# Expert outputs scattered to their tokens in a fused vision-tower kernel

## The edit

Each row scattered into `expert_in` gets four more numbers: its token, the code of its first expert, and its two weights. Stage B works out from them which of the two choices a row is and to which row of `expert_out` (by choice, then by token) it belongs, multiplies the output by its weight, and scatters it there with two indirect DMAs a block on GpSimd. Rows that pad a block go to a spare area. Stage C then reads two contiguous pieces an item and adds them. The row-number arithmetic between stages A and B is gone. The loops of stage B are written out on all engines.

```diff
-        expert_in = nc.dram_tensor("expert_in", (E * REGION + BLK, D), F32, kind="Internal").ap()
-        expert_out = nc.dram_tensor("expert_out", (NB * BLK, D), F32, kind="Internal").ap()
+        expert_in = nc.dram_tensor("expert_in", (E * REGION + BLK, RW), F32, kind="Internal").ap()
+        expert_out = nc.dram_tensor("expert_out", (3 * tokens + 2 * BLK, D), F32, kind="Internal").ap()
...
+                    pool.tensor_scalar(rows[z.s][:, :, TOKEN], C("token")[0:G, :], float((2 * z.n + z.s) * T), None,
+                                       ALU.add).then_inc(token_ready, 1)
...
+                    hold(pool, route_step, z.upto(ROUTE, ROUTE))
...
-            def store(b):
-                hold(sp, rows_out_ready[b.s], b.k + 1)
-                sp.dma_start(expert_out[bass.DynSlice(b.n * BLK, BLK), :].rearrange("(p c) d -> p (c d)", c=CB),
-                             rows_out[b.s][:].rearrange("p c d -> p (c d)")).then_inc(block_stored[b.s], 16)
...
-            with sp.Fori(1, GROUPS) as i:
+            for i in range(1, GROUPS):
                 for q in range(BR):
-                    store(Block(i - 1, q))
                     load(Block(i, q))
...
+        def b_pool(pool):
+            def store(b):
+                hold(pool, dest_ready[b.s], b.k + 1)
+                hold(pool, rows_out_ready[b.s], b.k + 1)
+                for c in range(CB):
+                    pool.indirect_dma_start(
+                        out=expert_out[:, :], out_offset=bass.IndirectOffsetOnAxis(ap=dest[b.s][:, c:c + 1], axis=0),
+                        in_=rows_out[b.s][:, c, :], in_offset=None).then_inc(block_stored[b.s], 16)
...
                 if not b.first():
-                    pe.wait_ge(rows_out_ready[b.s], b.k)
+                    pe.wait_ge(sums_ready[b.s], b.k)
...
-            with pe.Fori(1, GROUPS - 1) as i:
+            for i in range(1, GROUPS - 1):
...
+            def shares(b):
+                expert = w_blk[b.q][:, WCOLS - 1:WCOLS]
+                first_pick = rows_in[b.q][:, :, FIRST]
+                v.wait_ge(r_landed[b.q], 16 * b.i + 16)
+                v.wait_ge(w_landed[b.q], 16 * b.i + 16)
+                v.tensor_scalar(second[b.s][:], first_pick, expert, float(tokens), ALU.not_equal, ALU.mult
+                                ).then_inc(share_step[b.s], 1)
+                v.scalar_tensor_tensor(out=share0[b.s][:], in0=first_pick, scalar=expert, in1=rows_in[b.q][:, :, W0],
+                                       op0=ALU.is_equal, op1=ALU.mult).then_inc(share_step[b.s], 1)
+                v.scalar_tensor_tensor(out=share1[b.s][:], in0=first_pick, scalar=expert, in1=rows_in[b.q][:, :, W1],
+                                       op0=ALU.not_equal, op1=ALU.mult).then_inc(share_step[b.s], 1)
...
+                if not b.first():
+                    v.wait_ge(block_stored[b.s], 16 * CB * b.k)
+                v.wait_ge(share_step[b.s], 4 * b.k + 3)
+                v.tensor_tensor(share[b.s][:], share0[b.s][:], share1[b.s][:], ALU.add).then_inc(share_step[b.s], 1)
+                v.tensor_tensor(dest[b.s][:], rows_in[b.q][:, :, TOKEN], second[b.s][:], ALU.add
+                                ).then_inc(dest_ready[b.s], 1)
...
             def block(b, final=False):
                 if not final:
                     take_in(following(b))
+                shares(b)
                 v.wait_ge(y_done[b.s], b.k + 1)
-                if not b.first():
-                    v.wait_ge(block_stored[b.s], 16 * b.k)
-                v.tensor_tensor(rows_out[b.s][:], YB[b.s].rearrange("p (c d) -> p c d", c=CB),
-                                w_blk[b.q][:, WCOLS - D:WCOLS].unsqueeze(1).to_broadcast([128, CB, D]), ALU.add
-                                ).then_inc(rows_out_ready[b.s], 1)
+                v.tensor_tensor(sums_y[b.s][:], YB[b.s].rearrange("p (c d) -> p c d", c=CB),
+                                w_blk[b.q][:, WCOLS - 1 - D:WCOLS - 1].unsqueeze(1).to_broadcast([128, CB, D]), ALU.add
+                                ).then_inc(sums_ready[b.s], 1)
+                v.wait_ge(share_step[b.s], 4 * b.k + 4)
+                v.wait_ge(sums_ready[b.s], b.k + 1)
+                for c in range(CB):
+                    last = v.tensor_scalar(rows_out[b.s][:, c, :], sums_y[b.s][:, c, :], share[b.s][:, c:c + 1], None,
+                                           ALU.mult)
+                last.then_inc(rows_out_ready[b.s], 1)
...
+                for choice in range(2):
+                    sp.dma_start(ycho[x.s][:, choice, :, :].rearrange("p g d -> p (g d)"),
+                                 expert_out[choice * tokens + (2 * x.n + x.s) * T:choice * tokens + (2 * x.n + x.s + 1) * T,
+                                            :].rearrange("(p g) d -> p (g d)", g=NG)).then_inc(gathered[x.s], 16)
...
-            def gather(x):
-                hold(pool, place_ready, x.upto(1, 1))
-                if x.old(2):
-                    hold(pool, ysum_step, x.upto(YSUM, -YSUM))
-                for k in range(2 * NG):
-                    pool.indirect_dma_start(
-                        out=ycho[x.s][:, k, :], out_offset=None, in_=expert_out[:, :],
-                        in_offset=bass.IndirectOffsetOnAxis(ap=place[x.s][:, k:k + 1], axis=0)
-                    ).then_inc(gathered[x.s], 16)
-
             def weighted_sum(x):
-                pool.wait_ge(gathered[x.s], 16 * 2 * NG * (x.n + 1))
-                w = weights[:, bass.DynSlice(x.n * 4 * NG + x.s * 2 * NG, 2 * NG)]
-                pool.tensor_tensor(ycho[x.s][:], ycho[x.s][:], w.unsqueeze(2).to_broadcast([G, 2 * NG, D]), ALU.mult
-                                   ).then_inc(ysum_step, 1)
+                pool.wait_ge(gathered[x.s], 32 * (x.n + 1))
                 pool.wait_ge(x2_landed[x.s], 16 * x.n + 16)
+                pool.tensor_tensor(x2c[x.s][:], x2c[x.s][:], ycho[x.s][:, 0, :, :], ALU.add).then_inc(ysum_step, 1)
```

More of the change, by code:

```diff
@@ L58 @@
 E2 = 16
+RW = D + 4
+TOKEN, FIRST, W0, W1 = D, D + 1, D + 2, D + 3
 EPS = 1e-5
@@ L123, in const_tiles @@
     parts = {
+        "token": p[:, None] * NG + np.arange(NG)[None, :],
+        "dump": p[:, None] * CB + np.arange(CB)[None, :],
         "center": np.eye(128) - 1.0 / D,
@@ L215, in build @@
         quad = sb("quad", [128, QH])
-        place = [sb(f"place{s}", [G, 2 * NG], I32) for s in range(2)]
         loaded = sem("loaded")
@@ L275, in build @@
         pool2, pool4 = sb("pool2", [128, T // 2], F32, mem_a), sb("pool4", [128, T // 4], F32, mem_a)
-        rows = pair("rows", [G, NG, D])
+        rows = pair("rows", [G, NG, RW])
         logit, lmask, cand = pair("logit", [G, NG, E]), pair("lmask", [G, NG, E]), pair("cand", [G, NG, E])
         pick1, pick2, picks = pair("pick1", [G, NG, E]), pair("pick2", [G, NG, E]), pair("picks", [G, E * NG])
-        top1, top2, best = pair("top1", [G, NG]), pair("top2", [G, NG]), pair("best", [G, NG])
+        top1, top2, best2 = pair("top1", [G, NG]), pair("top2", [G, NG]), pair("best2", [G, NG])
         wexp, wsum = pair("wexp", [G, NG]), pair("wsum", [G, NG])
@@ L305, in build @@
                                                         sems("scattered"))
-        chosen_new = sem("chosen_new")
-        ROUTE = 23
+        chosen_new, token_ready = sem("chosen_new"), sem("token_ready")
+        ROUTE = 22
         A0, A1, B0, B1 = P[0][0], P[0][1], P[1][0], P[1][1]
@@ L382, in step @@
                     hold(sp, rows_ready, z.upto(2, 2))
-                    sp.dma_start(x2_dram[row_range(z.n, z.s), :], rows[z.s][:].rearrange("p g d -> p (g d)")
-                                 ).then_inc(x2_stored[z.s], 16)
+                    sp.dma_start(x2_dram[row_range(z.n, z.s), :].rearrange("p (g d) -> p g d", d=D),
+                                 rows[z.s][:, :, 0:D]).then_inc(x2_stored[z.s], 16)
             for s in range(2):
@@ L749, in step @@
                         act.wait_ge(x2_stored[z.s], 16 * z.n)
-                    nc.scalar.activation(rows[z.s][:, 0:4, :].rearrange("p g d -> p (g d)"), A0[0:G, 0, 0:4 * 128],
+                    nc.scalar.activation(rows[z.s][:, 0:4, 0:D],
+                                         A0[0:G, 0, 0:4 * 128].rearrange("p (g d) -> p g d", d=D),
                                          ACT.Copy).then_inc(rows_ready, 1)
@@ L758, in step @@
                     act.wait_ge(route_step, z.upto(ROUTE, 1))
-                    nc.scalar.activation(rows[z.s][:, 4:NG, :].rearrange("p g d -> p (g d)"),
-                                         A0[0:G, 1, 0:(NG - 4) * 128], ACT.Copy).then_inc(rows_ready, 1)
+                    nc.scalar.activation(rows[z.s][:, 4:NG, 0:D],
+                                         A0[0:G, 1, 0:(NG - 4) * 128].rearrange("p (g d) -> p g d", d=D),
+                                         ACT.Copy).then_inc(rows_ready, 1)
                 if y:
@@ L892, in step @@
                 if z:
-                    route_best(v, z, logit, pick1, 3)
+                    if z.old(2):
```

(97 more changed lines are left out.)

25 lines of the change are left out of this document (5 added, 20 removed).

## The computation

```python
logits = x @ gate_w + gate_b
topv, topi = jax.lax.top_k(logits, K)               # K = 2 of E = 8
probs = jax.nn.softmax(topv, axis=-1)
w = jnp.sum(jax.nn.one_hot(topi, E, dtype=x.dtype) * probs[..., None], axis=-2)
h = jax.nn.gelu(jnp.einsum('bsd,edf->ebsf', x, e_w1) + e_b1[:, None, None, :])
ye = jnp.einsum('ebsf,efd->ebsd', h, e_w2) + e_b2[:, None, None, :]
moe = jnp.einsum('ebsd,bse->bsd', ye, w)
x = _ln(moe + x, ln3_g, ln3_b)
```

## Where the time went without the edit

| | |
|---|---|
| time, median of 3 executions | 3331.24 us (3326.76 to 3332.42) |
| the profiled execution | 3335.43 us, its span 3333.4 us |
| TensorE / VectorE / ScalarE / GpSimd busy | 82% / 58% / 54% / 36% of the span |
| stage A, to about 1203 us | TensorE busy 1085.75 of the first 1250 us |
| stage B, about 1208 to 1782 us | TensorE busy 150.00 of the 150 us from 1250 us on, granted clock 1.00, DMA share 0.75 |
| stage C, about 1784 us to the end | TensorE busy 891.17 of the 1200 us from 2000 us on, granted clock 0.84, DMA share 0.15 |
| scatters of stage A | 384, 1016 ns each on GpSimd |
| gathers of stage C | 384, 954 ns each on GpSimd |
| bias add of stage B | 152, 424 ns each on VectorE |
| landing of a contiguous store of stage B | 3.3 us median |
| instruction packets (queue q8) | 1 from 1240 to 1775 us; 5 from 2005 to 2055 us |

### Its profile

How to read it: one execution, slowest core, us unless ns; L and a number is a source line. 1 busy time by engine, 2 the same in 40 slices (tenths; PEclk the granted TensorE clock), 3 DMA queues, 4 the chain that set the end, 5 groups by cost and what they waited for, 6 DMA issues and landing times.

```text
span 3333.4 us, 69506 instructions
## 1 busy us (share of the span) xinstructions
PE 2735.5 (82%) x25177; PEld 2130.9 (64%) x25177; DVE 1918.3 (58%) x4883; ACT 1810.5 (54%) x3853; POOL 1192.1 (36%) x996
## 2 busy tenths in 40 slices
PE   6999999999999869999995677777777777777787
PEld 4666666666666559999994555555555555555565
DVE  4878888788887742222222455565556555655566
ACT  4776777777767634444442444554445444544454
POOL 1455655555555520000003444333433343334320
PEclk9999999999999879999997878888788788888888
DMA  3222322223221147777773111111111111111110
GB/s 118 88 79 75 102 76 95 79 75 101 76 90 63 35 147 229 228 228 230 228 227 109 25 38 44 43 39 28 44 43 39 27 43 43 40 27 44 43 30 25
DMA packets 137709, 287.09 MB, mean 86 GB/s; under 512 B 25440, under 2 KB 82784, under 8 KB 133344
## 3 DMA queue, kind: packets, MB, share of 16 engines
q1 hardware_dynamic: 112864, 245.68, 23.3%
q0 software_dynamic: 24576, 37.80, 4.4%
HBM read 215.08 MB, written 68.29 MB: 85 GB/s over the span
## 4 chain that ended last, share of the span: by engine, by line
PE 34%; DVE 8%; ACT 7%; issue 7%; another core or an unknown queue 6%; POOL 1%; DMA 0%; SPq 0%; DVEq 0%; ACTq 0%; POOLq 0%
PE psum L1180 8%; PE psum L1171 8%; PE psum L1557 3%; PE psum L1517 2%; ACT nrows L1734 2%; PE psum L1522 2%; PE psum L1574 2%; ACT ex L1770 2%; DVE inv L1870 2%; PE psum L1587 2%; ACT r L1740 1%; ACT r L1742 1%; PE psum L1542 1%; DVE qdiag L1855 1%
## 5 line engine op out<-in xcount | busy, mean ns | idle before, releaser
L1483 POOL DMA_INDIRECT ycho<-expert_out,place x384 | 366.4, 954 | 1073.1 <-DVE place L1847 965.5
L1770 ACT ACTIVATE ex<-psum,smin 128x80 f32<-128x80 f32 x1152 | 281.2, 330 | 374.9 <-DVE smin L1863 363.5
L1215 ACT ACTIVATE hid<-psum,w_blk 128x256 f32<-128x256 f32 x608 | 269.0, 473 | 325.1 <-PE psum L1171 325.1
L1045 POOL DMA_INDIRECT expert_in<-rows,slot_i x384 | 390.0, 1016 | 136.3 <-issue 112.0
L1557 PE MATMUL psum<-keys,qdiag 64*64 64x80 f32 x4608 | 303.8, 259 | 140.7 <-issue 133.9
L1870 DVE RECIPROCAL inv<-psum 128x64 f32<-128x64 f32 x288 | 158.6, 551 | 444.2 <-remote 371.7
L1557 PEld LDWEIGHTS psum<-keys,qdiag 64*64 64x64 f32 x4608 | 226.3, 149 | 230.1 <-issue 187.8
L513 PE MATMUL psum<-xn,w_in 128*128 128x288 f32 x1024 | 314.5, 433 | 33.5 <-DVE xn L872 15.7
L1180 PE MATMUL psum<-w_blk,hid 128*128 128x128 f32 x2432 | 297.0, 275 | 0.0
L1171 PE MATMUL psum<-x_t,w_blk 128*128 128x256 f32 x1216 | 289.5, 381 | 2.2 <-DMA w_blk<-w_exp_in 2.2
L1180 PEld LDWEIGHTS psum<-w_blk,hid 128*128 128x128 f32 x2432 | 284.2, 192 | 0.1
(11 more groups left out here) (257 smaller groups left out, 5767.6 us busy)
## 6 DMA issues: line engine op xcount, KB each, us to landing
w_blk<-w_exp_in SPq DMA_DIRECT2D x152, 578.0 KB, 4.1
xin<-x_in SPq DMA_DIRECT2D x32, 1716.0 KB
rows_in<-expert_in SPq DMA_DIRECT2D x152, 128.0 KB, 2.4
expert_out<-rows_out SPq DMA_DIRECT2D x152, 128.0 KB, 3.3
h_dram<-h SPq DMA_DIRECT2D x32, 288.0 KB
x_dram<-rows SPq DMA_DIRECT2D x32, 288.0 KB, 2.5
h1c<-h_dram SPq DMA_DIRECT2D x32, 288.0 KB
x2c<-x_dram SPq DMA_DIRECT2D x32, 288.0 KB
```

The lines of the kernel that those rows point to most:

```text
L1045: pool.indirect_dma_start(out=expert_in[:, :], out_offset=bass.IndirectOffsetOnAxis(ap=slot_i[z.s][:, n:n + 1], axis=0), in_=rows[z.s][:, ...
L1215: nc.scalar.activation(hid[b.s][:, c, :], HB[b.s][c % HK], ACT.Gelu_apprx_tanh, bias=w_blk[b.q][:, FF + FC * D + c:FF + FC * D + c + 1]).t ...
L1483: pool.indirect_dma_start(out=ycho[x.s][:, k, :], out_offset=None, in_=expert_out[:, :], in_offset=bass.IndirectOffsetOnAxis(ap=place[x.s] ...
L1770: done = nc.scalar.activation(ex[u][:, b, in_window(qb)], score_bank(u)[:, b * QK:(b + 1) * QK], ACT.Exp, bias=smin[u % RING][:, b:b + 1], ...
```

## On the chip

Change in run time: -11.0%.

The changed kernel takes 2967.36 us (median of 8; 2959.11 to 2971.63) against 3331.83 us before (median of 8). The ratio is 0.8902, 95% interval 0.8888 to 0.8916. The profiled execution has a span of 2956.5 us at a mean granted clock of 0.973 (before: 3333.4 us at 0.903).

A forecast was written before the change was run, and what follows sets the result against it. Stage C was taken to decide, bound by neither busiest engine, with TensorE busy three quarters of it. The terms: 3331 - 390 - 20 + 45 = 2966, rounded to 2970 us; range 2880 to 3130 us.

The forecast's parts named there:

- 390 + 20 us gained: Stage C: 390 us from 30 steps without gathers, about 20 us from the first gather and the weighing.
- 33.5 us a step: Stage C: step time allowed without gathers, with two contiguous loads and two GpSimd adds left, against 46.6 us before.
- TensorE's instructions arriving late: Stage C: TensorE's instructions come late while indirect DMAs run; the written-out stage fetches five instruction packets in 50 us.
- the unnamed waits: Stage C, step with a gather: VectorE waits 8.83 us for something unnamed, until just after the gather has landed.
- "issue": Stage C, step with a gather: TensorE stands idle 4.36 us under this heading, read as late instructions.
- under 5 us: Stage A: its time should move by less than this.
- +45 us: Stage B: up to 0.3 us a block lost to the ring of buffers and to instruction fetches.
- the ring of buffers: Stage B: for each of two buffers, issues, landing and small operations, together near 7 us, must close in 7.5 us.
- fetches: Stage B: instruction fetches now happen beside scatters, in a stage that fetched once before; part of the 45 us.
- The rival by which scatters starve TensorE: Stage B: scatters starve TensorE of instructions, 10 us a block, 950 us more, kernel near 3870 us; slower given 0.06.
- The 3.73 us a block: Stage B: TensorE busy without a gap, 574 us for 152 blocks, given as this pace.
- "Unrolling can give nothing there": Stage B: writing out the loops gains nothing, since TensorE is busy without a gap.

The follow-up runs named there:

- three other kernels: Changed kernel plus 12 unread DMAs of 96 rows a step of stage C: indirect scatters 3413.06 us, plain DMAs 2975.26 us, indirect gathers 3410.19 us.

## Looking back

### Why the prediction was right in its total and where its steps missed

The main cause of the measured outcome is that the 12 indirect gathers a step in stage C are gone. With those alone replaced by contiguous loads, the old kernel's stage C fell from 1551.4 to 1141.8 us, 410 of the 447 us that the change saves there. While GpSimd's indirect DMAs are in flight, TensorE's results reach the engines that wait for them late: ScalarE got the attention's keys 7.2 us after their matmuls began, and 1.3 us once the gathers were gone.

**Stage C, forecast at 390 + 20 us gained, measured at 447 us.** The forecast compared two neighbouring steps of the kernel before, with 524 matmuls each: 46.6 us with a gather, 32.0 us without. That reading held. From the first to the last copy of the queries, steps fell from 46.55 to 32.62 us on average (31 steps, 432 us), and from stage B's end to the first copy 48.4 us became 33.2 us. The forecast, 33.5 us a step over 30 steps, was a little cautious. Part of the gain is the clock: the mean granted clock of a step went from 0.85 to 1.00 once TensorE no longer stood idle, and its 524 matmuls from 34.8 to 29.9 us.

**"TensorE's instructions arriving late", wrong.** That was the mechanism given for the long steps of stage C. With stage B's loops rolled up no instruction was fetched from 1300 to 1700 us, and the scatters still lengthened stage B from 570.2 us to 646.7 us. And stage C is written out in the changed kernel too, where the unnamed waits of ScalarE and VectorE are gone, and they stay away when 12 plain DMAs a step are added. The sign that was overlooked stood in the old trace: ScalarE got the keys 7.9 us after TensorE had begun the four matmuls that make them, so begun work completed late, and "issue" ahead of the next matmuls was only the echo. The Trainium skill, Runtime: NRT & Kernel Launch, "Instruction fetch mechanics", says that instructions are streamed in blocks of 16 KiB and that the cost is mostly hidden; the trace agrees, with 3.734 us for a block of stage B both rolled without scatters (the kernel before) and written out without scatters.

**What holds TensorE back.** Put back into the changed kernel where nobody waits for them, 12 indirect gathers or scatters a step made it 3410 and 3413 us; 12 plain DMAs by GpSimd with the same packets and bytes left it at 2975 us. So it is the indirect form on GpSimd, not traffic, direction, queue or the wait for the data. The plain DMAs are also issued faster (516 against 955 ns each), and what in the indirect form does it was not separated. The Trainium skill, SBUF — State Buffer, "SBUF: two separate sides", says that TensorE waits for no one at its on-chip memory ports and that DMA and compute can't slow each other. No run here measured a port, but a slowdown of compute beside DMAs is there and the measurement decides: a step with 12 indirect DMAs beside the matmuls takes 14 us longer. By what path they reach TensorE stays open, and so does whether the matmuls end late or only the signal of it is late.

**Stage A, forecast at under 5 us, measured at 38.6 us.** This is the term that was mis-sized; the sum had nothing for it. GpSimd writes the tokens' numbers between its last addition and its scatters, and waits once more; the first scatter starts 1.85 us after that addition instead of 0.16 us. The last ones then run beside the router's matmuls, whose logits reach VectorE 3.8 instead of 2.4 us after they begin, and each of 31 items takes 35.9 instead of 34.7 us. With that write moved to the start of the step (and stage B's stores made plain) stage B began at 1214.5 us, where the five kernels with this stage A unedited began it at 1250 to 1262 us. The forecast had the effect in hand for stage C and did not ask which matmuls a scatter moved by a microsecond would meet.

**Stage B, forecast at +45 us, measured at +31.3 us.** The size is less far off than it looks: three other kernels with the same stage B took 44 to 47 us more than the kernel before. But the two causes named, the ring of buffers and fetches, are not the ones. VectorE's waits for landed scatters are there (35.6 us, 45 times, from 1260 to 1780 us), but no wait of TensorE is put down to VectorE. VectorE's new operations left time to spare: with the blocks stored plainly and all of them kept, the stage took 570.3 us, as before. What grew is the time from a block's first matmul to its first Gelu, from 0.64 to 0.84 us, and 152 times the 0.20 us are 30 us: TensorE's completions delayed by scatters. The rival by which scatters starve TensorE, at 6 us a block and 950 us in all, did not come. (The 3.73 us a block of the forecast is the pace of the old trace; 574 us over 152 blocks would be 3.78.)

**"Unrolling can give nothing there", wrong.** It was argued from a stage that had no scatters, where TensorE had no gap. With scatters in it, the rolled stage takes 646.7 us and the written-out one 601.5 us (up to 617.1 us in other kernels); the whole kernel 3003.59 and 2967.36 us. Why is not known.

The total came out at 2967.36 us for a forecast of 2970, and that closeness is luck, because the misses cancel. Against the sum, stage A cost 38.6 us more, stage C gave 36.8 us more and stage B cost 13.7 us less, together 12 us less; the profiled execution took 2958.41 us, 9 us under the median. The range and the direction stood on the one comparison that held.

### What to carry to other kernels

Before costing indirect DMAs on GpSimd by their issue time or their bytes, look at which matmuls run beside them: put them where no matmuls or a few long ones run (an advice from the rows below, not from a test of its own), or replace them with contiguous DMAs, even at the price of an indirect DMA in another stage. Where a consumer waits for "remote" while TensorE's record of the work ended long before, suspect late completion, and not TensorE's instruction supply. A step that by chance lacks the suspect is a free experiment in the old trace: here it gave the size of the gain, while the account of why was wrong.

### What the runs showed of the hardware that was not expected

- With twelve spare indirect gathers of 96 rows beside stage C's float32 matmuls, ScalarE waited up to 12.6 us for the keys (from 2200 to 2800 us). With twelve plain DMAs from the same engine it waited 0.23 us.
- What an indirect DMA costs depends on what runs beside it. In stage B, two scatters for each block of 26 matmuls cost 0.2 us a block (31.3 us over 152 blocks), 0.1 us for each scatter, and 0.3 us a block in three other kernels; in stage C the cost was 14 us for 12, 1.2 us for each. Stage B has larger matmuls, but also fewer scatters in the same time and two buffers that hide a delay; no run separates these. One sign speaks for the matmuls: in stage A of the changed kernel, from 300 to 1100 us, ScalarE waited 0.23 us on average for results of matmuls of 288 columns (`rf`) beside the scatters, as before, while VectorE's wait for the router's, of 8 columns, rose from 0.95 to 2.38 us.
- The same scatters cost 0.5 us a block (76.5 us over 152 blocks) when the loops around them were rolled, though without scatters stage B took 570.2 us rolled and 570.3 us written out.
